# Narrower products of the low probabilities with the values in one attention layer of four

**Trace summary.** How to read it: one execution, slowest core, us unless ns; L and a number is a source line. 1 busy time by engine, 2 the same in 40 slices (tenths; PEclk the granted TensorE clock), 3 DMA queues, 4 the chain that set the end, 5 groups by cost and what they waited for, 6 DMA issues and landing times. The chain is left out here.

```text
span 1846.0 us, 45892 instructions
## 1 busy us (share of the span) xinstructions
PE 1733.4 (94%) x15880; PEld 1654.1 (90%) x15880; DVE 1600.9 (87%) x5359; ACT 1559.0 (84%) x3634; POOL 864.7 (47%) x1492
## 2 busy tenths in 40 slices
PE   0689999999999999999999999999999999999984
PEld 0678999999999999999999999999999999998874
DVE  6478999999999999999999999999999999988763
ACT  2368999888999988889998888999988889998873
POOL 4224444455544444555445455544445554444442
PEclk8699999999999999999999999999999999999998
DMA  5000000000000000000000000000000000000000
GB/s 168 12 18 8 19 24 19 24 25 24 13 24 19 19 24 25 24 13 24 19 20 23 25 24 16 21 19 25 19 25 24 25 13 25 19 13 19 19 18 12
DMA packets 31206, 43.83 MB, mean 24 GB/s; under 512 B 3328, under 2 KB 26880, under 8 KB 30976
## 3 DMA queue, kind: packets, MB, share of 16 engines
q1 hardware_dynamic: 30976, 40.91, 7.1%
HBM read 32.38 MB, written 8.52 MB: 22 GB/s over the span
## 5 line engine op out<-in xcount | busy, mean ns | idle before, releaser
L782 POOL TENSOR_TENSOR cx<-cx,rden 128x64 f32<-128x64 f32 x256 | 69.8, 294 | 510.9 <-DVE cx L1433 510.9
L926 ACT ACTIVATE pb<-lg,hmin 128x256 f32<-128x256 f32 x512 | 227.3, 500 | 41.2 <-DVE hmin L1415 36.4
L973 PE MATMUL ps<-wout,hid 128*128 128x256 f32 x1536 | 226.6, 290 | 1.2 <-DVE fu L1441 0.9
L752 POOL TENSOR_SCALAR ea<-ea,rs 128x256 f32<-128x256 f32 x256 | 127.5, 510 | 209.8 <-DVE rs L1371 209.4
L973 PE MATMUL ps<-pT,whs 128*128 128x256 f32 x1536 | 210.5, 287 | 0.0
L973 PE MATMUL ps<-wh,hT 128*128 128x256 f32 x1536 | 204.6, 286 | 0.2 <-DVE whs L1331 0.2
L1415 DVE CUSTOM_DVE_ANT_0 lg<-ps,maskp 128x256 f32<-128x256 f32 x512 | 190.5, 420 | 14.9 <-PE ps L1167 11.7
L973 PEld LDWEIGHTS ps<-wout,hid 128*128 128x128 f32 x1536 | 195.4, 190 | 5.5 <-issue 1.0
L1423 DVE TENSOR_TENSOR pT<-ps,pT 128x512 f16<-128x512 f32 x256 | 170.4, 687 | 29.0 <-ACT pT L934 25.2
L973 PEld LDWEIGHTS ps<-pT,whs 128*128 128x128 f32 x1536 | 193.0, 192 | 0.3 <-issue 0.2
L973 PEld LDWEIGHTS ps<-wh,hT 128*128 128x128 f32 x1536 | 189.6, 191 | 0.4 <-DVE whs L1331 0.4
(11 more groups left out here) (188 smaller groups left out, 4788.9 us busy)
## 6 DMA issues: line engine op xcount, KB each, us to landing
tbc<-t_dram SPq DMA_DIRECT2D x32, 512.0 KB, 3.8
xin<-x_in SPq DMA_DIRECT2D x32, 256.0 KB, 2.9
out<-xs SPq DMA_DIRECT2D x32, 256.0 KB, 2.2
t_dram<-st_rows SPq DMA_DIRECT2D x128, 1.0 KB
xs<-a_heads SPq DMA_DIRECT2D x4, 128.0 KB, 6.7
pT<-a_heads SPq DMA_DIRECT2D x4, 128.0 KB, 5.5
lg<-W_out SPq DMA_DIRECT2D x2, 256.0 KB, 5.6
tb<-adj SPq DMA_DIRECT2D x1, 256.0 KB, 2.8
```

The lines of the kernel that those rows point to most:

```text
L752: last = pool.tensor_scalar(ea(g)[:, c, :], ea(g)[:, c, :], rs[g][:, c:c + 1], 1.0, ALU.mult, ALU.mult)
L926: last = act.activation(pb[h % 2][:, c, :], lg[h % 2][:, c, :], ACT.Exp, bias=hmin[h % 2][:, c:c + 1], scale=-1.0)
L973: last = pe.matmul(dst, lhs(a, t), rhs(b, t), start=(not low and opens and n == 1), stop=(low is not False and closes and n == terms * len ...
```

**Timings so far.**

- time, median of 3 runs (lowest to highest): 1848.74 us (1847.44 to 1849.46)
- span of the profiled execution: 1846.0 us
- TensorE, matmuls busy: 1733.4 us (94%)
- TensorE, weight loads busy: 1654.1 us (90%)
- VectorE busy: 1600.9 us (87%)
- ScalarE busy: 1559.0 us (84%)
- GpSimd busy: 864.7 us (47%)

**Computes.**

```python
def _L2_gnn_ref(h, adj, Wq, bq, Wk, bk, Wv, bv, Wo, bo):
    ...
    scores = jnp.einsum('bhqd,bhkd->bhqk', q, k) * scale
    scores = jnp.where(mask, -jnp.inf, scores)
    attn = jax.nn.softmax(scores, axis=-1)
    out = jnp.einsum('bhqk,bhkd->bhqd', attn, v)
    out = out.transpose(0, 2, 1, 3).reshape(b, n, D_MODEL)
    return out @ Wo.T + bo
...
x = x + _L2_gnn_ref(h, adj, ...)      # h = relu(layernorm(x)); the other layers likewise
```

**Change tried.** The column of ones moves ahead of the three parts of the values. The low part of the probabilities then meets only the first 65 columns (the ones and two parts), and the high part all 97 as before. Left out is the product of the low part of the probabilities with the third part of the values. The gather reads the sums in column 0 and the parts behind it.

```diff
-    VC = 3 * DH + 1
+    VC, VLOW = 3 * DH + 1, 2 * DH + 1
...
         def v_part(k):
-            return v3[:, :, :, k * DH:(k + 1) * DH]
+            return v3[:, :, :, 1 + k * DH:1 + (k + 1) * DH]
...
                         for n, (part, kc) in enumerate(((0, 0), (0, 1), (1, 0), (1, 1))):
-                            last = pe.matmul(ps[:, at0:at0 + VC], pT16[h % 2][:, part, kc, blk(c)],
-                                             v3[:, kc, h, :], start=(n == 0), stop=(n == 2 * C - 1))
+                            width = VLOW if part else VC
+                            last = pe.matmul(ps[:, at0:at0 + width], pT16[h % 2][:, part, kc, blk(c)],
+                                             v3[:, kc, h, 0:width], start=(n == 0), stop=(n == 2 * C - 1))
...
-                    dve.reciprocal(rden[:], o[:, :, 3 * DH])
+                    dve.reciprocal(rden[:], o[:, :, 0])
...
-                            in_=o[:, hh * C:hh * C + C, 0:3 * DH].rearrange("p c (t d) -> p c d t", t=3))
+                            in_=o[:, hh * C:hh * C + C, 1:VC].rearrange("p c (t d) -> p c d t", t=3))
```

**Estimate beforehand.** The prediction took TensorE as the bound: 1024 matmuls times 13.3 ns gave 13.7 us, of which 70%, 9.5 us, came off 1848.74 us for 1839.2 us. The range was 1834.5 to 1847.0 us.

**Outcome.** About level: a run takes 0.27% less time than it did.

The changed kernel takes 1843.39 us (median of 11 runs, 1842.41 to 1844.65) against 1848.19 us for the kernel before in the same comparison: 4.8 us less, a ratio of 0.9973 with a 95% interval of 0.9966 to 0.9981. The profiled execution has a span of 1842.6 us.

A forecast was written before the change was run, and what follows sets the result against it.

The forecast's parts named there:

- The step that TensorE sets the pace, from its 99.57% busy time: From 900 to 1000 us TensorE is busy 99.57% at granted clock 1.00, against VectorE 91.62% and ScalarE 89.90%.
- The step that each narrow matmul saves 13.3 ns, 13.7 us in all: Product with the values: 32 columns less at 2.4 GHz save 13.3 ns in each of 1024 matmuls, 13.7 us.
- The rival, that the weight load of 128 columns already sets the 45 ns: At the product with the values narrowing saves nothing, time stays 1848.7 us; no own chance, within 0.2% had 0.17.
- The step that nothing is added by the layout: Column of ones moves to the front: no instruction added, order kept, gather still reads three parts; its wait is 1.5 us.
- The step that 70% of the saving arrives, 9.5 us: Of 13.7 us saved on TensorE an estimated 70% arrives, 9.5 us off 1848.74; hidden small stalls and hand-overs take the rest.
- The mechanism: VectorE and ScalarE, at nine tenths, hand the probabilities on in fixed order; where TensorE arrives early it waits.

**Why the prediction was right in direction and too large.**

**The main cause.** The narrower matmuls save nearly what their columns say, 12.8 us of TensorE's time, but half of them stand ahead of a hand-over at which TensorE waited in every batch before the change: the product of the normalised rows with the score weights. It waits for VectorE, behind a ScalarE copy that is queued behind another normalisation, which waits for GpSimd. What heads 0 to 3 save, 0.20 us a batch, is waited away there: 0.05 us at a turning of rows just ahead, which waits for the same normalisation, and 0.15 us at the product itself, where the idle time ahead of the weight load grew from 0.25 to 0.37 us. With only heads 0 to 3 narrowed the kernel took 1848.64 us against 1848.27, no gain; with only heads 4 to 7 narrowed it took 1844.04 us, and a batch 53.22 us, the same as with all heads narrowed (53.23; 53.41 before). With GpSimd's reciprocal root on that chain replaced by a constant in both kernels, the change was worth 9.3 us (1839.65 to 1830.39) in place of 4.8, and 0.29 us a batch in place of 0.18.

**The step that TensorE sets the pace, from its 99.57% busy time.** Half right. In the kernel before, TensorE stood some 0.27 us of every batch at that product: with GpSimd's reciprocal root on the chain to it replaced by a constant, and nothing else changed, the batch went from 53.41 to 53.14 us, and all of the gain appeared at that product. The matmul rows overlap and hid the wait: none is shown for that product's matmuls, while its start and that of the product with the values ahead lay 0.61 us apart in place of 0.33. The weight loads' rows did show it: 0.25 us of idle time ahead of that product, waiting for VectorE, in each of 22 batches. In the whole run the weight loads waited 13.9 us for those rows at two products of each batch, the matmuls 1.5 us.

**The step that each narrow matmul saves 13.3 ns, 13.7 us in all.** Nearly held: 12.5 ns by the spacing (eight more cost 0.31 us in place of 0.36), 12.8 us in all. The rival, that the weight load of 128 columns already sets the 45 ns, fell: with the same weight loads the mean spacing of both widths is 38.75 ns, and a narrow one's 32.5 ns if the wide ones keep 45. In the Trainium skill, "TensorE: Matmul & The Clock Gate", section "Back-to-back issue gap", the gap of an isolated matmul at 2.4 GHz is N/2.4 + 2.5 ns, an estimate of 42.9 and 29.6 ns for 97 and 65 columns. The trace's 45 and 32.5 ns, at a granted clock of 1.00, lie 2 to 3 ns above, 12.5 ns apart against 13.3. For a stream of weight loads and matmuls the same section of the Trainium skill gives some 81 ns at 128 columns. The stream here, at 97 columns, comes out nearer to the isolated gap, and the measured 45 ns decides.

**The step that nothing is added by the layout.** Held: the ones ahead of the values at full width took 1848.5 us against 1848.27, with the same 53.41 us per batch.

**The step that 70% of the saving arrives, 9.5 us.** This is the one that failed: 4.8 of 12.8 us arrived, 37%. The mechanism was named rightly, that TensorE arrives early at a fixed order's hand-over and waits, but it was put at the hand-over of the probabilities, where the product's wait stayed at 1.9 us in the whole run, before and after. The share was a guess and not read from rows. That 1843.39 us still fell between the stated 1834.5 and 1847.0 us is owed to the width of that range, from the whole saving down to an eighth of it, and not to the share. What decides is which products lie between which waits: 4 of 8 heads kept their saving (0.19 us of 0.20 per batch), the others kept none. Another wait, for GpSimd's scaled probabilities, takes 0.10 us more per batch at one place and gives it back at the next turning of probabilities.

**The chain itself.** In one batch of the changed kernel the rows that ScalarE had to copy for that product were turned by 930.30 us; the copy began at 931.34, behind a normalisation that had waited 0.79 us for GpSimd. The Trainium skill, "Perfetto Trace Analysis", section "Tensor Engine Instruction (MATMUL, LD_WEIGHTS)", calls ScalarE, VectorE and GpSimd strict first-in, first-out. The trace agrees: though its rows were ready 1.04 us earlier, the copy did not pass the normalisation.

**What stays open.** With the chain shortened, heads 0 to 3 keep 0.10 of their 0.20 us; the rows show VectorE's own work up to the hand-over (the low part ends at 976.39 us, the product starts at 976.44), but that it takes the rest was not tried. Nor was the copy moved ahead of the normalisation in ScalarE's order; that this place in the queue holds it is read from the rows, and the run with the shorter GpSimd step agrees. Of the 9.3 us with the short chain, 7.9 come from the batches' spacing; why the rest came at the ends of the run is open.

**What to carry to other kernels.**

In a fixed order of many engines, do not multiply a saving by a share of success: list the waits of the busiest engine around one batch, put the shortened instructions between them, and count only those that do not run into a wait that is set elsewhere. Where a busy share is made of overlapping records, look at the idle time ahead of the weight loads too, and compare the start-to-start distance of neighbouring groups with what the same pair takes elsewhere; 0.25 us ahead of one weight load in every batch, and 0.61 us in place of 0.33, were the wait that the busy share of 99.57% did not show. The spacing of batches in the steady part is a finer measure than the total: here the two kernels that gained nothing came within 0.01 us of the 53.41 us before, and 0.18 us stood out clearly, where the totals of one kernel spread by 2 us and more.

**What the runs showed that was not expected.**

Narrowing heads 4 to 7 alone gave as much per batch as narrowing all (53.22 and 53.23 us). And replacing two small GpSimd instructions on 128x2 elements (0.71 us for the power) by one, which leaves out the reciprocal root, gave the kernel before 8.8 us, more than the change itself. In the rows the queue behind them moved with it: ScalarE's normalisation, its next copy, VectorE's low part and TensorE's product.
